# A non-local attention layer's last row of sends split between two queues, and ScalarE's order at its end rearranged

## The diff under test

- The exponentials of the last row (cells 124 to 127) and the transposes behind them go from steps 128, 130, 132, 134 to 128, 130, 131, 132.
- The inverse of unit 14 goes from step 131 to 130 and that of unit 15 from 139 to 137; the last unit's sums from 136 to 133. ScalarE's copy follows one step behind its inverse.
- ScalarE's residual part of block 6 goes from step 134 to 133 and that of the last block from 138 to 139.
- Of each of the last row's four cells SyncE issues quarters 0 and 1, and GpSimd quarters 2 and 3, with semaphores of their own.
- SyncE's fetch of x for block 6 goes from behind cell 120 to behind cell 124.

```diff
-    LAST_AFFINE_AT, LAST_SUMS_AT = 138, 136
+    LAST_AFFINE_AT, LAST_SUMS_AT = 139, 133
-    NL_LAST_AT, AFFINE_LAST_AT = 129, 134
+    NL_LAST_AT, AFFINE_LAST_AT = 129, 133
+    EXPS_LAST_AT = (128, 130, 131, 132)
+    INV_LAST_AT = (130, 137)
...
+        self.half_sent = [sem(f"half_sent{c}") for c in range(ROW_CELLS)]
...
     def sent(self, n):
-        return self.cell_sent[n % self.RING], 64 * (n // self.RING + 1)
+        return self.cell_sent[n % self.RING], 64 * (n // self.RING) + (64 if n < CELLS - ROW_CELLS else 32)
...
     def behind(self, s, lag):
-        last = CELLS - ROW_CELLS
-        if s - lag < last:
-            return [s - lag] if s >= lag else []
-        c, odd = divmod(s - lag - last, 2)
-        return [last + c] if not odd and c < ROW_CELLS else []
+        return [s - lag] if lag <= s < CELLS - ROW_CELLS + lag else []
+
+    def last_row(self, s):
+        return [CELLS - ROW_CELLS + c for c in range(ROW_CELLS) if self.EXPS_LAST_AT[c] == s]

     def flips(self, s):
-        early = [n for n in self.behind(s, self.FLIP_LAG) if n < CELLS - ROW_CELLS]
-        return early + [n for n in self.behind(s, self.EXP_LAG) if n >= CELLS - ROW_CELLS]
+        return self.behind(s, self.FLIP_LAG) + self.last_row(s)
...
     def inverses(self, s):
-        return [u for u in range(UNITS) if s == (self.INV_AT + u * UNIT_CELLS if u else self.INV_FIRST_AT)]
+        steps = [self.INV_AT + u * UNIT_CELLS for u in range(UNITS - 2)] + list(self.INV_LAST_AT)
+        steps[0] = self.INV_FIRST_AT
+        return [u for u in range(UNITS) if s == steps[u]]
...
+    def send_quarters(self, engine, n, quarters, done):
+        r, c = divmod(n, ROW_CELLS)
+        tiles = slice(c * CELL // P, (c + 1) * CELL // P)
+        for a in quarters:
+            engine.dma_start(self.pT[:, r % self.SLOTS, a, tiles, :].bitcast(F32).rearrange("p k q -> p (k q)"),
+                             self.cells[a * QB:(a + 1) * QB, n % self.RING, :].rearrange("i (d x) -> i d x", d=P // QB)
+                             ).then_inc(done, 16)
...
# SyncE, send(n)
-            tiles = slice(c * CELL // P, (c + 1) * CELL // P)
-            for a in range(P // QB):
-                sp.dma_start(...)
+            self.send_quarters(sp, n, range(P // QB) if r < L // P - 1 else range(2), self.cell_sent[n % self.RING])
...
-            if at == 0 and 0 <= b < self.KEPT:
+            if at == 0 and 0 <= b < self.KEPT - 1:
                 fetch_x(b + 1)
+            if n == CELLS - ROW_CELLS:
+                fetch_x(self.KEPT)
...
# GpSimd, behind its last split of layer one
+        for n in range(CELLS - ROW_CELLS, CELLS):
+            r = n // ROW_CELLS
+            pool.wait_ge(self.pv_done, (r - self.SLOTS) // 2 + 1)
+            pool.wait_ge(self.flipped, n + 1)
+            self.send_quarters(pool, n, range(2, P // QB), self.half_sent[n % ROW_CELLS])
...
# ScalarE, prob_high(m)
+                if u == UNITS - 1:
+                    act.wait_ge(self.half_sent[j // 2], 32)
...
-            for n in self.behind(s, self.EXP_LAG):
+            for n in self.behind(s, self.EXP_LAG) + self.last_row(s):
                 exp(n)
```

More of the change, by code:

```diff
@@ L325, in send @@
             sp.wait_ge(self.flipped, n + 1)
-            tiles = slice(c * CELL // P, (c + 1) * CELL // P)
-            for a in range(P // QB):
-                sp.dma_start(self.pT[:, r % self.SLOTS, a, tiles, :].bitcast(F32).rearrange("p k q -> p (k q)"),
-                             self.cells[a * QB:(a + 1) * QB, n % self.RING, :].rearrange("i (d x) -> i d x", d=P // QB)
-                             ).then_inc(self.cell_sent[n % self.RING], 16)
+            self.send_quarters(sp, n, range(P // QB) if r < L // P - 1 else range(2), self.cell_sent[n % self.RING])
         def fetch_theta(b):
```

## What the kernel has to compute

```python
# layer 0: non-local attention over 4096 tokens (C = 256, Ch = 128), on the group-normed x
s = xf * gate
theta = einsum('oc,ncl->nol', theta_w, s) + theta_b[None, :, None]
phi   = einsum('oc,ncl->nol', phi_w, s) + phi_b[None, :, None]
g     = einsum('oc,ncl->nol', g_w, s) + g_b[None, :, None]
attn  = softmax(einsum('nci,ncj->nij', theta, phi), axis=-1)
nl    = einsum('ncj,nij->nci', g, attn)
x     = x + s + einsum('oc,ncl->nol', out_w, nl) + out_b[None, :, None]
# layer 1: linear attention with 8 heads of 32, on the group-normed x
q = softmax(q, axis=2) * scale; k = softmax(k, axis=3); v = v / n
context = einsum('bhdn,bhen->bhde', k, v)
out = einsum('bhde,bhdn->bhen', context, q)
x = x + layernorm_over_channels(w_out @ out + b_out) * g
```

## Where the time went without the edit

| | before |
|---|---|
| time, median of 3 (us) | 568.6 (568.13 to 576.52) |
| profiled execution: time / span of the slowest core (us) | 566.1 / 564.4 |
| spans of the 8 cores (us) | 561.1 to 564.4 |
| busy share PE / DVE / ACT / POOL | 93% / 83% / 69% / 61% |
| sends `pT<-cells`: issues, KB each, median us from issue to landing | 512, 128.0, 2.7 |

### Its profile

How to read it: one execution, slowest core, us unless ns; L and a number is a source line. 1 busy time by engine, 2 the same in 40 slices (tenths; PEclk the granted TensorE clock), 3 DMA queues, 4 the chain that set the end, 5 groups by cost and what they waited for, 6 DMA issues and landing times. The chain is left out here.

```text
span 564.4 us, 9212 instructions; the slowest of 8 cores (561.1 to 564.4 us)
## 1 busy us (share of the span) xinstructions
PE 525.6 (93%) x3222; PEld 467.0 (83%) x3222; DVE 466.0 (83%) x737; ACT 391.3 (69%) x600; POOL 343.5 (61%) x193
## 2 busy tenths in 40 slices
PE   0699999999999999999999999999997899999893
PEld 0577888999999999989999999998997789887872
DVE  3755889989889889879988988987987789888567
ACT  3434688878968877888886787788786735454453
POOL 5450018788978888979897888898880233333010
PEclk9999999999999999999999999999998999999998
DMA  8300788788888879888878887987986824422203
GB/s 214 121 1 1 225 242 191 209 226 201 198 213 227 216 166 254 218 189 243 214 194 210 205 233 175 240 218 193 245 214 165 249 93 76 76 38 38 39 19 130
DMA packets 114894, 96.18 MB, mean 170 GB/s; under 512 B 38304, under 2 KB 106144, under 8 KB 114848
## 3 DMA queue, kind: packets, MB, share of 16 engines
q1 hardware_dynamic: 114848, 95.60, 66.2%
HBM read 16.39 MB, written 8.39 MB: 44 GB/s over the span
## 5 line engine op out<-in xcount | busy, mean ns | idle before, releaser
L425 POOL TENSOR_TENSOR pT<-pT,ph 128x1024 fp32r<-128x1024 f32 x92 | 221.0, 2410 | 86.3 <-ACT ph L683 86.2
L869 DVE TENSOR_SCALAR_CACHE_REDUCE cells<-psA 128x1024 f32<-128x1024 f32 x128 | 154.3, 1205 | 35.7 <-PE psA L443 31.1
L879 DVE STREAM_TRANSPOSE cells<-cells 128x1024 f32<-128x1024 f32 x128 | 158.2, 1236 | 3.6 <-ACT cells L630 3.6
L683 ACT ACTIVATE ph<-pT 128x1024 fp32r<-128x1024 f32 x104 | 110.1, 1059 | 57.2 <-PE psO L530 43.7
L630 ACT ACTIVATE cells<-cells,nm 128x1024 f32<-128x1024 f32 x128 | 145.7, 1138 | 2.7 <-DVE nm L874 2.5
L528 PE MATMUL psO<-ph,gT_h 128*128 128x256 f32 x512 | 128.9, 284 | 0.3 <-ACT ph L683 0.3
L530 PE MATMUL psO<-ph,gT_l 128*128 128x256 f32 x512 | 128.3, 283 | 0.0
L439 PE MATMUL psA<-phi_h,th 128*128 128x512 f32 x256 | 103.2, 403 | 1.4 <-DVE phi_l L836 0.9
L528 PEld LDWEIGHTS psO<-ph,gT_h 128*128 128x128 f32 x512 | 97.9, 191 | 5.1 <-ACT ph L683 0.5
L530 PEld LDWEIGHTS psO<-ph,gT_l 128*128 128x128 f32 x512 | 97.7, 191 | 4.6
L443 PE MATMUL psA<-phi_l,th 128*128 128x512 f32 x256 | 100.5, 393 | 0.0
(11 more groups left out here) (194 smaller groups left out, 760.0 us busy)
## 6 DMA issues: line engine op xcount, KB each, us to landing
pT<-cells SPq DMA_DIRECT2D x512, 128.0 KB, 2.7
cells<-in_x SPq DMA_DIRECT2D x7, 512.0 KB, 10.6
xr<-in_x SPq DMA_DIRECT2D x7, 512.0 KB, 4.8
l_kT<-l_ke SPq DMA_DIRECT2D x28, 128.0 KB, 3.2
th_d<-th_out SPq DMA_DIRECT2D x6, 512.0 KB, 4.5
th<-th_d SPq DMA_DIRECT2D x6, 512.0 KB, 4.8
x_d<-xr SPq DMA_DIRECT2D x6, 512.0 KB, 3.8
l_xs<-x_d SPq DMA_DIRECT2D x6, 512.0 KB, 10.4
```

Of the source, the lines that this page charges most:

```text
L425: ins = pool.tensor_tensor(p, p.bitcast(F32), high.bitcast(F32), ALU.subtract)
L683: ins = act.activation(self.ph[:, m % 2, :, :].rearrange("p k (a q) -> p a k q", q=QB), self.turned(u, at).bitcast(F32), ACT.Copy)
L869: ts_(self.cell(n), self.score_tile(n), 1.0, None, ALU.mult, ALU.max, accum_out=self.mx[:, r % 2, c:c + 1]).then_inc(self.evaced, 1)
L879: dve.transpose(self.cell(n), self.cell(n)).then_inc(self.flipped, 1)
```

## Forecast, written ahead of the run

Layer one's end was taken as bound by a chain of exponential, transpose, send, split and weighing; reordering gains about 5.5 us, less 1 us for GpSimd's sends, so 4.5 us: predicted 564.0 us, range 561.0 to 568.5.

## Measured

The edit saved 0.9% of the run time.

| | before | after |
|---|---|---|
| time, median of 6 runs (us) | 568.4 (567.1 to 576.5) | 563.1 (562.3 to 563.9) |
| ratio, 95% interval | | 0.991 (0.990 to 0.993) |
| profiled execution: time / span of the slowest core (us) | 566.1 / 564.4 | 562.9 / 561.1 |
| last row's maximum to last weighing of layer one, mean of 8 cores (us) | 31.5 (29.7 to 32.9) | 28.2 (27.3 to 29.1) |
| last weighing of layer one to the end, profiled core (us) | 112.8 | 112.8 |

The stretch in the fourth row begins with VectorE's last `nm` (the last row's maximum) and ends where VectorE starts the last weighing (`rb<-psO,rb`). All of the profile's gain lies in it: 3.3 us in the mean of the cores, 3.3 us between the slowest cores' spans, nothing behind it. The medians lie 5.3 us apart, and the profiled execution of before took 566.1 us, less than its median.

What follows compares the result with a forecast made beforehand.

Steps and rivals of the forecast that it cites:

- Where the gain lies: End of layer one, about 417 to 455 us: chain of exponential, transpose, send, split, weighing; TensorE's 3.50 and 2.29 us go.
- The step behind it: Stepping the changed order through with the rows' durations: last weighing ends near 446 instead of 451.6 us, about 5.5 us earlier.
- need not restart slowly: TensorE at the first copy: with the 3.50 us idle gone it avoids a slow restart; no separate size given.
- SyncE's queue as full: Last seven cells: 28 issues in 20.89 us, 0.75 us each, without a gap to speak of.
- its relief: SyncE keeps 20 of 28 issues and one fetch, about 15.5 us; last send leaves at about 433 instead of 438 us.
- the third and the fourth of the last row: ScalarE's last exponentials: these two no longer stand behind the send wait, so the last ones move up about 4 us.
- The rival that was feared: GpSimd takes 3 us an issue, last send lands at 451 us, kernel ends about 572.5 us; no separate chance given.
- The deduction: 1 us off the 5.5 us gain for GpSimd's issue cost, unknown; at 2 us each, half the gain would go.
- The pace behind: End of layer one: TensorE's waits partly hide in VectorE's splits, which become the pace; no separate size given.

## Looking back

### Why the prediction was right, and which of its terms were off

The main cause, stated outright: ScalarE's two copies of the inverse sums stood late in its own list (the first behind the wait for a send, the second behind the residual part and the last split), and TensorE, which needs each copy for an output projection, idled 3.50 and 2.29 us for them on the slowest core. The change puts both copies ahead. With nothing but this in the old kernel the time fell to 564.3 us, 0.9947 of before (0.9922 to 0.9971), against 563.1 us and 0.991 (0.990 to 0.993) with the whole change. With nothing but this undone in the new kernel, both idle times came back (2.48 and 3.59 us on the slowest core) and the kernel took 1.0095 of the time of before, on a chip at 0.85 of the clock; at full clock that was not seen.

**Where the gain lies.** The prediction put it between the last row's maximum and the last weighing of layer one. That stretch fell from 31.5 to 28.2 us in the mean of the eight cores, and nothing behind it moved. The two copies alone bring it to 28.8 us, the whole new order without the split to 27.6 us, each in one profiled execution. So 2.7 us are the copies', about 1.2 us more come from the earlier exponentials and sums, the moved residual parts and the fetch together, and the split takes some 0.6 us back. One part of the 1.2 us is seen: with the copies alone TensorE idled 1.4 to 1.5 us for the last sums on every core, and 0.9 us at that place on seven of eight cores with the whole change. The rest was not taken apart.

**The size.** A gain of 4.5 us was forecast, 564.0 us, and 5.3 us came, 563.1 us. The step behind it was too large: the last weighing was to begin near 446 us instead of 451.6, a gain of 5.5 us before 1 us was taken off, and began at 448.3 us on the slowest core, 3.3 us earlier. That the medians still differ by 5.3 us is in part luck: the other 2 us show in no kept trace. The prediction also mentioned the clock ("need not restart slowly") and gave it no price, though its 451.6 us held the loss. Before, TensorE's granted clock fell in this stretch on five of the eight cores, behind idle times of 2.91 to 3.50 us, down to its lower level, 1.2 GHz: a 512-column matmul took 0.63 us instead of 0.40. Those cores needed 31.7 to 32.9 us for the stretch; the three whose clock stayed, with idle times of 2.35 to 3.22 us, needed 29.7 to 30.6. Less that idle time, it is 27.3 to 27.4 us on the three, 28.7 to 28.9 us on the three where the clock fell once, and 29.8 and 30.0 us on the two where it fell at both of TensorE's idle times. By these rows, as an estimate, one fall cost 1.4 us and two 2.5 us, 1.2 us in the mean of the cores. After, the clock fell on one core. A time is set by the slowest core, so a fall on any core can lengthen it. That more falls make the other 2 us fits the lower mean granted clock of the slowest core in runs of before (0.985 to 0.992, against 0.990 to 0.995 after), but is not shown. The Trainium skill, in "TensorE: Matmul & The Clock Gate", section "What's actually happening", says that an idle TensorE is put at half of its clock and that the moment is not tied to the kernel's start; the trace agrees, with 3.22 us idle on a core that kept its clock and 2.91 us on one that lost it.

**The sends.** The prediction read SyncE's queue as full, 28 issues of 0.75 us without a gap, and let its relief carry the order: last send out at about 433 us, each landing after 2.7 us. The reading was wrong: an issue took 0.61 us in the median, and SyncE waited 1.9 to 3.0 us on the eight cores for VectorE's transposes at that place. With the split SyncE was done at 434.8 us, but its sends issued from 424 us on landed after 4.2 to 5.3 us (the median of each core), against 2.7 to 3.1 us with all sends on SyncE, and GpSimd's landed after 4.6 us. ScalarE's wait for the first of them stayed: 2.0 us in the mean of the eight cores against 2.4 before, and 1.3 us with all sends back on SyncE. Counted from the last row's maximum, that first rounding began after 11.1 us before, 11.2 us with the new order alone and 11.9 us with the split. That is the term that missed: the split brought the landing no earlier where the chain waits for it. The DMA engines were busy 0.97 of the time from 425 to 430 us with the split and 0.64 with all sends back on SyncE; that they set the landing is argued from this, not tested alone. With all sends back on SyncE the last one left at 437.5 us and the kernel still took 563.1 us. The Trainium skill, in "DMA: Bandwidth & Descriptors", section "Issuing engines are not separate DMA queues", says the same in general: what several issuing engines save is time on the sequencer.

**The exponentials.** The prediction had the third and the fourth of the last row behind the wait for the send. Only the fourth stood there (433.07 us, the wait ended at 430.90); the third had started at 426.79, ahead of the wait. The last transpose did move up by some 4 us, from 434.4 to 430.2 us.

**The rival that was feared.** GpSimd was to make the kernel slower at 3 us an issue, 572.5 us, and 1 us of the gain was taken off for its price. The 572.5 us is not worked out: a split 8 us late (451 instead of 443 us) on 568.6 us would give 576.6, and near 572 only if the gain is taken off as well. GpSimd paid 0.54 to 0.63 us an issue. The deduction named the wrong price: not the issue but the landing got dearer, and the kernel gained nothing that could be measured from the split.

**The pace behind.** VectorE's splits were to become the pace. They do in part: between 432.8 and 446.4 us it has eight splits of 1.2 us, and it still stands 1.4 us for ScalarE's rounding twice.

### What to carry to other kernels

Where an engine works through one list, look for a cheap instruction that another engine needs and that stands behind a wait of its own engine: two 0.36 us copies moved ahead were worth about 3 us here (a ratio of 0.9947), and splitting the sends gained nothing that could be measured. Before a queue's issues are split, look whether the queue waits for its data, and whether data lands earlier for it: here SyncE waited up to 2.5 us for a transpose, and landing grew from about 2.8 to about 4.8 us. A wait of some 3 us on TensorE can cost more than its length, since the clock may fall behind it: about 1.4 us more here, on five of eight cores.

### What the runs showed of the hardware

GpSimd issues a send of 128 KB in 0.54 to 0.63 us, about what SyncE takes (0.59 us in the median). With both queues active SyncE's last six issues took 1.06 us each in the mean on the slowest core. The median landing of the sends issued between 419 and 439 us rose from 2.7 us to 3.4 us (SyncE) and 4.6 us (GpSimd); on a chip at 0.85 of the clock, with the DMA engines busy 0.70 of the time, GpSimd's landed after 3.3 us.
